# A graph attention stage: maxima from the slopes in SBUF, features and destination scores in one product, the last heads in two parts

## Chip, cores and metric

One core of one Trainium2 chip. The metric is the device time of one execution in microseconds, as the median of the runs.

## What is computed

128 nodes with 768 features pass a first graph layer (dense products, three message-passing rounds, attention over 8 heads of 96) and then a second layer, graph attention over 12 heads of 64. The change touches the second, which the reference gives per edge (`src`, `dst`, 2048 edges):

```python
hv = h.reshape(n, H, DIN)                       # n = 128, H = 12, DIN = DOUT = 64
ft = einsum('nhd,od->nho', hv, W)
a1, a2 = sum(ft * attn_l, -1), sum(ft * attn_r, -1)
e = leaky_relu(a1[src] + a2[dst], 0.2)
m = segment_max(e, dst);  w = exp(e - m[dst])
denom = segment_sum(w, dst)
alpha = w / maximum(denom[dst], 1e-16)
agg = segment_sum(alpha * ft[src], dst)
out = relu(agg + einsum('nhd,od->nho', hv, W_res))
return x + out
```

## The kernel before, in words

The edges become a dense 128x128 matrix of counts, `countT`, and a `mask` of -1e30 where no edge is. So each head has a dense 128x128 tile of scores with the destination on the partitions. The 768 features are six chunks of 128 (`C` = 6), each with two heads; `hT` holds the normalised input of the layer, transposed. Engines run their own programs, in the order in which the text lists them, and meet only in semaphores (`wait_ge`, `then_inc`); nothing reorders them. `link` makes VectorE wait for its own last instruction.

Most of the time before the last stage goes to fp32 products whose weights are streamed and split in a high part (ScalarE, `high`, L750) and a low part (VectorE, `low`, L991), three products for each tile (L358, L361, L367). `attention_constants` (L742) is put between two `high` of the second message-passing round; it fills the block-diagonal `wbd` of W and W_res, which GpSimd cleared at the start. VectorE fills `vlr`, the vectors W^T attn_l and W^T attn_r of each head (L1016).

The last stage, in the names of the code:

- `gat_scores(part)`, TensorE, for parts of 1, 1, 2 and 2 chunks (`Z_PARTS`, with the PSUM bank of the scores): for each chunk a product with 2 columns, the destination halves a2 (L635, bank of `A_BANKS`), then for each head a product of 128 columns (L640) that adds the source half a1 to the mask that lies in the bank already.
- VectorE: `a_out` copies the destination halves to `a_dst` (L1145); `maxima(part)` takes the negated maximum of the raw scores in PSUM (L1151); `shifts(g)` adds a_dst and applies the slope to it, two small instructions (L1159, L1161), which gives `nzm`, the negated maximum of e.
- ScalarE: `slopes(part)` computes leaky_relu(score + a_dst) into `zl`, one instruction per head (L880), and waits for the maximum of its part; `exp_weights(g)` takes exp(zl + nzm) into `w`, one per head (L888), in groups of four heads (`ZG`).
- TensorE: `gat_features(b)` multiplies two chunks by `wbd`, 256 columns (L653), which gives features and residual halves; VectorE or ScalarE copies both out (`features_out`, `residual_out`; L1167, L1173, L865, L871). `turn_weights(g)` transposes four heads of `w` (L670). `weigh(g)`, VectorE, multiplies by the counts (L1179). `gather(g)`, TensorE, multiplies by `ft` with a column of ones, so 65 columns per head (L683): sums and the denominator.
- VectorE: `weight_sums` (L1188), `reciprocals` (L1192), four `scaled_plus_residual` (L1197: sum times reciprocal plus residual, from PSUM) and one `result` (L1204: relu and + x1) for each group; SyncE then stores 256 columns.

Of the kernel before, what the change touches and what calls it, by code (L numbers as in the profile page):

```python
# [5 lines left out]
ALU = mybir.AluOpType  # L6
ACT = mybir.ActivationFunctionType
AX = mybir.AxisListType
# [30 lines left out]
NO_EDGE = 5e28  # L39
# [22 lines left out]
def build(nc, x, idx, ef, wstream, we, wo, biases, small_in, out):  # L62
    ctx = ExitStack()
    with ctx:
# [118 lines left out]
        lowest = sb("lowest", [128, NH1])  # L183
        shift = sb("shift", [128, NH1])
        ft = late([128, NH1, DH1 + 1])
        res = late([128, NH1, DH1])
# [44 lines left out]
        ft_psum, res_ready = sem("ft_psum"), sem("res_ready")  # L231
        ft_ready = [sem(f"ft_ready{g}") for g in range(NG)]
        lowest_ready, res0_ready = sem("lowest_ready"), sem("res0_ready")
# [29 lines left out]
        def features(b, t):  # L263

            return banks[1 + b][:].rearrange("p (c t h o) -> p c t h o", c=2, t=2, h=2)[:, :, t, :, :]
# [48 lines left out]
        def _(pool):  # L314
# [9 lines left out]
            nc.gpsimd.memset(wbd[:], 0.0).then_inc(wbd_zero, 1)  # L324
            nc.gpsimd.memset(vlr[:], 0.0).then_inc(wbd_zero, 1)
# [11 lines left out]
        def _(pe):  # L337
# [307 lines left out]
            def gat_features(b):  # L645

                if 1 + b == A_BANKS[3]:
                    pe.wait_ge(a_ready, 4)
                if 1 + b == Z_PARTS[1][2]:
                    pe.wait_ge(slope_ready, 2)  # L650
                    pe.wait_ge(nzm_ready, 1)
                for c in (2 * b, 2 * b + 1):
                    mm = pe.matmul(banks[1 + b][:, c % 2 * 256:c % 2 * 256 + 256], hT[:, c, :], wbd[:],  # L653
                                   start=True, stop=True)
                mm.then_inc(ft_psum, 1)
# [7 lines left out]
            xhat_turn(1 + L)  # L663
            for part in range(4):
                gat_scores(part)

            def turn_weights(g):
                pe.wait_ge(w_ready, g + 1)
                for h in range(ZG):
                    mm = pe.transpose(banks[T_BANKS[g]][:, h * 128:(h + 1) * 128], w[:, g * ZG + h, :], ident[:])  # L670
                mm.then_inc(wT_psum, 1)

            def gather(g):

                pe.wait_ge(wT_ready, g + 1)
                pe.wait_ge(ft_ready[g], 1)
                pe.wait_ge(ft_ones, 1)
                if g < 2:
                    pe.wait_ge(slope_ready, g + 3)
                    pe.wait_ge(nzm_ready, g + 2)  # L680
                for h in range(ZG):
                    hh = g * ZG + h
                    mm = pe.matmul(banks[S_BANKS[g]][:, h * (DH1 + 1):(h + 1) * (DH1 + 1)], wT[:, hh, :], ft[:, hh, :],  # L683
# [15 lines left out]
        @block.scalar  # L699
        def _(act):  # L700
# [36 lines left out]
            def attention_constants():  # L737

                act.wait_ge(wbd_zero, 1)
# [551 lines left out]
```

## Time and profile before

| | |
|---|---|
| median of 3 runs | 157.0 us (157.0 to 157.02) |
| profiled execution, its own time | 157.02 us |
| its span, first to last instruction | 155.2 us |
| PE (TensorE) busy | 145.5 us, 94% |
| DVE (VectorE) busy | 135.2 us, 87% |
| ACT (ScalarE) busy | 107.2 us, 69% |

Times of the trace are microseconds from the span's start. PE is the matmul of TensorE and PEld its weight load, which overlap; the ends of matmuls are modelled. A busy time is the union of what runs on an engine. Instructions of one engine can overlap in the trace, the next one starting before the last has written; so the distance between two starts says more of a long row of them than the duration of one. The chain of work is followed back from the last instruction, at each step to what released it. Names of tiles in shared memory stand under the name of the memory ("ring", "shared").

### The profile page before, as it was taken

To read this page: it belongs to the slowest core of one execution; us is meant where nothing else is said; L and a number is where in the kernel's file an instruction comes from. 1 tells how busy PE (TensorE), PEld (TensorE's weight loads), DVE (VectorE), ACT (ScalarE), POOL (GpSimd) and SP (SyncE) were. 2 spreads that over 40 slices of the span, in tenths; PEclk is the share of its full clock that TensorE was granted. 3 is DMA by queue.
4 is the path that set the end of the run, shared out by engine and by line. 5 is a ranking of instruction groups with operands and counts; after the bars stand their busy time and mean duration, and the time that the engine had idled before them with its cause. 6 is when DMAs were issued, how large, how long until landed. Compare 5 with 4: busy or idle time off the path is not lost.

```text
span 155.2 us, 2700 instructions
## 1 busy us (share of the span) xinstructions
PE 145.5 (94%) x1001; PEld 136.0 (88%) x1001; DVE 135.2 (87%) x243; ACT 107.2 (69%) x190; POOL 3.4 (2%) x15
## 2 busy tenths in 40 slices
PE   6989999999979999979999989999999999989970
PEld 6988999998959999959999977999999999869860
DVE  6987896999879999978999978999695997786794
ACT  3069614986596798769498759498697897457930
POOL 4000300000000000000000000000000000000000
PEclk9999999999999999999999999999999999999996
DMA  4999899999999999996878991284000000000001
GB/s 123 388 426 376 297 420 425 427 423 428 420 418 430 420 420 409 371 375 202 287 238 295 349 417 59 52 358 204 0 0 2 0 4 0 0 0 0 4 34 68
DMA packets 5858, 37.13 MB, mean 239 GB/s; under 512 B 1044, under 2 KB 1622, under 8 KB 2390
## 3 DMA queue, kind: packets, MB, share of 16 engines
q1 hardware_dynamic: 5625, 36.77, 60.0%
q10 hardware_dynamic: 221, 0.20, 0.4%
q8 instruction: 8, 0.13, 0.3%
q14 instruction: 4, 0.03, 0.1%
HBM read 36.52 MB, written 0.39 MB: 238 GB/s over the span
## 4 chain that ended last, share of the span: by engine, by line
PE 79%; DVE 17%; issue 2%; ACT 1%; DVEq 0%; ACTq 0%
PE bank L358 19%; PE bank L361 19%; PE bank L367 19%; DVE xhat L946 4%; PE bank L483 3%; DVE stats L936 2%; DVE shared L924 2%; PE bank L640 2%; PE bank L388 2%; PE bank L348 2%; PE bank L570 2%; PE bank L394 2%; DVE shared L955 2%; DVE ring L1197 2%; PE bank L405 1%
## 5 line engine op out<-in xcount | busy, mean ns | idle before, releaser
L991 DVE TENSOR_TENSOR w_lo<-ring,w_hi 128x1152 fp32r<-128x1152 f32 x52 | 68.9, 1352 | 2.2 <-ACT w_hi L750 2.1
L750 ACT CAST w_hi<-ring 128x1152 fp32r<-128x1152 f32 x52 | 58.8, 1159 | 8.5 <-PE bank L367 4.3
L358 PE MATMUL bank<-w_hi,aggT_hi 128*128 128x384 f32 x90 | 21.4, 345 | 0.0
L361 PE MATMUL bank<-w_lo,aggT_hi 128*128 128x384 f32 x90 | 20.7, 337 | 0.0
L367 PE MATMUL bank<-w_hi,aggT_lo 128*128 128x384 f32 x90 | 20.5, 342 | 0.0
L358 PE MATMUL bank<-w_hi,nodesT_hi 128*128 128x384 f32 x78 | 19.6, 358 | 0.1
L361 PE MATMUL bank<-w_lo,nodesT_hi 128*128 128x384 f32 x78 | 17.9, 337 | 0.0
L367 PE MATMUL bank<-w_hi,nodesT_lo 128*128 128x384 f32 x78 | 17.8, 336 | 0.0
L361 PEld LDWEIGHTS bank<-w_lo,aggT_hi 128*128 128x128 f32 x90 | 15.9, 188 | 0.4 <-DVE w_lo L991 0.4
L358 PEld LDWEIGHTS bank<-w_hi,aggT_hi 128*128 128x128 f32 x90 | 15.7, 188 | 0.6 <-ACT aggT_hi L716 0.5
L367 PEld LDWEIGHTS bank<-w_hi,aggT_lo 128*128 128x128 f32 x90 | 15.6, 188 | 0.1
L361 PEld LDWEIGHTS bank<-w_lo,nodesT_hi 128*128 128x128 f32 x78 | 13.8, 188 | 0.3 <-DVE w_lo L991 0.2
L367 PEld LDWEIGHTS bank<-w_hi,nodesT_lo 128*128 128x128 f32 x78 | 14.0, 188 | 0.0
L358 PEld LDWEIGHTS bank<-w_hi,nodesT_hi 128*128 128x128 f32 x78 | 13.3, 189 | 0.8 <-ACT nodesT_hi L808 0.4
L378 PE MATMUL bank<-ones 128*128 128x128 bf16 x124 | 9.7, 248 | 1.3 <-POOL ones L317 1.3
L378 PEld LDWEIGHTS bank<-ones 128*128 128x128 bf16 x124 | 9.2, 113 | 1.8 <-POOL ones L317 1.3
L706 ACT ACTIVATE std<-mv,eps 128x1 f32<-128x1 f32 x5 | 1.5, 294 | 13.4 <-DVE mv L939 13.4
L729 ACT CAST nodesT_hi<-bank 128x384 fp32r<-128x384 f32 x8 | 3.8, 479 | 9.6 <-PE bank L394 9.6
L388 PE MATMUL bank<-ident,xhat 128*128 128x128 f32 x30 | 6.1, 296 | 3.0 <-DVE xhat L946 2.2
L405 PE MATMUL bank<-shared 128*128 128x128 f32 x64 | 8.0, 278 | 0.4 <-DMA shared<-ef 0.4
L388 PEld LDWEIGHTS bank<-ident,xhat 128*128 128x128 f32 x30 | 3.2, 140 | 5.8 <-DVE xhat L946 5.6
L405 PEld LDWEIGHTS bank<-shared 128*128 128x128 f32 x64 | 7.5, 192 | 0.6 <-issue 0.6
(136 smaller groups left out, 205.2 us busy)
## 6 DMA issues: line engine op xcount, KB each, us to landing
ring<-wstream SPq DMA_DIRECT2D x26, 1152.0 KB, 9.9
ring<-wo SPq DMA_DIRECT2D x1, 2304.0 KB, 8.5
shared<-ef SPq DMA_DIRECT2D x4, 512.0 KB, 6.5
we_sb<-we SPq DMA_DIRECT2D x1, 768.0 KB, 5.0
x_sb<-x SPq DMA_DIRECT2D x1, 384.0 KB, 5.3
out<-ring SPq DMA_DIRECT2D x3, 128.0 KB, 1.7
small<-small_in ACTq DMA_DIRECT2D x1, 161.0 KB, 4.6
brow<-bias_p SPq DMA_DIRECT2D x6, 6.0 KB
```

The source lines that it names most:

```text
L348: pe.matmul(bank[:, 0:HF], pick[:, p // 32, :], brow[:, c + at:c + at + HF], start=start, stop=False)
L358: pe.matmul(bank[:, 0:HF], his[i], w_hi[:, js, i, :], start=start and i == 0, stop=False)
L361: pe.matmul(bank[:, 0:HF], his[i], w_lo[:, js, i, :], start=False, stop=False)
L367: mm = pe.matmul(bank[:, 0:HF], los[i], w_hi[:, j % JSLOTS, i, :], start=False, stop=stop and i == JU - 1)
L378: pe.matmul(banks[bank][:, 0:128], ones[:], ones[:], start=True, stop=True)
L388: mm = pe.transpose(turned(n, c)[1], xhat[:, c * 128:(c + 1) * 128], ident[:])
L405: mm = pe.matmul(banks[k][:, 0:128], ef_sb[:, j, k * 128:(k + 1) * 128], oh_dst[:, j, :], start=j == 0, stop=j == ET - 1)
L483: mm = pe.matmul(banks[6 + half][:, c % HC * 128:(c % HC + 1) * 128], nodes[:, c * 128:(c + 1) * 128], mixT[:], start=True, stop=True)
L729: nc.scalar.copy(nodesT_hi[:, half * HC:(half + 1) * HC, :], bank3(4 + half, HC)).then_inc(nodesT_hi_ready, 1)
L750: nc.scalar.copy(w_hi[:, j % JSLOTS, :, :], ring[:, g % SLOTS, part * JU:(part + 1) * JU, :]).then_inc(hi_ready, 1)
L946: V.tensor_scalar(xhat[:, a * 128:b * 128], halves[half][:, at:at + (b - a) * 128], mv[:, 0:1], rstd[:, 0:1], ALU.subtract, ALU.mult).then ...
L991: V.tensor_tensor(w_lo[:, j % JSLOTS, :, :], ring[:, g % SLOTS, part * JU:(part + 1) * JU, :], w_hi[:, j % JSLOTS, :, :].bitcast(F32), ALU ...
```

## The change

- GpSimd clears three tiles (`w_ft` of 6 x 130 columns, `v_src`, `w_res`) for two; ScalarE's `attention_constants` makes four copies for two: the feature half of W is written six times side by side in `w_ft`, W_res once in `w_res`. VectorE writes the destination vectors as columns 129 and 130 of each chunk of `w_ft`.
- `gat_scores`: the product with 2 columns becomes one with 130, which gives features and destination halves in one. `gat_features` goes; `residuals` computes W_res's half alone, 128 columns for each chunk, in two parts, and leaves it in PSUM.
- Slopes wait for scores and a_dst alone. `maxima` reads the slopes in SBUF, in five pieces (heads 0-1, 2-3, 4-7, 8-9, 10-11), and gives `nzm` at once; `shifts` goes.
- Features of the first eight heads are copied out by VectorE between the `a_out` and `maxima`, those of the last four by ScalarE after its exponentials.
- The groups of transposes, weighing and gather are 4, 4, 2 and 2 heads.
- The tail of a group: ScalarE multiplies the sums by the reciprocals (`scale`, one instruction per head) into `y`, VectorE adds the residual from PSUM (`add_residual`, 256 columns) and takes the result as before. The last two parts share one reciprocal.

The core of the diff:

```diff
@@ -27,8 +27,11 @@
-T_BANKS, S_BANKS = (4, 5, 6), (7, 0, 4)
 A_BANKS = (3, 4, 5, 1)
+W_PARTS = ((0, 4, 3, 7), (4, 8, 4, 3), (8, 10, 5, 4), (10, 12, 0, 5))
+R_BANKS = ((6, 0), (2, 4))
+MAXIMA = ((0, 2), (2, 4), (4, 8), (8, 10), (10, 12))
+FW = 2 * DH1 + 2
...
@@ -177,13 +179,11 @@
-wbd = sb("wbd", [128, 2, 128])
-vlr = sb("vlr", [128, C * 2 * NH1])
+w_ft = sb("w_ft", [128, C, FW])
+w_res = sb("w_res", [128, 128])
+v_src = sb("v_src", [128, NH1])
...
+def features(part):
+    a, b, _ = Z_PARTS[part]
+    return banks[A_BANKS[part]][:, 0:FW * (b - a)].rearrange("p (c f) -> p c f", f=FW)[:, :, 0:2 * DH1].rearrange(
+        "p c (h o) -> p c h o", h=2)
...
@@ -321,8 +322,9 @@
-    nc.gpsimd.memset(wbd[:], 0.0).then_inc(wbd_zero, 1)
-    nc.gpsimd.memset(vlr[:], 0.0).then_inc(wbd_zero, 1)
+    nc.gpsimd.memset(w_ft[:], 0.0).then_inc(wbd_zero, 1)
+    nc.gpsimd.memset(v_src[:], 0.0).then_inc(wbd_zero, 1)
+    nc.gpsimd.memset(w_res[:], 0.0).then_inc(wbd_zero, 1)
...
@@ -631,28 +633,24 @@
         a, b, bank = Z_PARTS[part]
         for c in range(a, b):
             pe.wait_ge(*((h_first, c + 1) if c < HC else (h_rest, 1)))
-            at = c * 2 * NH1 + NH1 + 2 * c
-            mm = pe.matmul(banks[A_BANKS[part]][:, 2 * (c - a):2 * (c - a) + 2], hT[:, c, :], vlr[:, at:at + 2],
+            mm = pe.matmul(banks[A_BANKS[part]][:, FW * (c - a):FW * (c - a + 1)], hT[:, c, :], w_ft[:, c, :],
                            start=True, stop=True)
         mm.then_inc(a_psum, 1)
         for c in range(a, b):
             for h in (2 * c, 2 * c + 1):
                 mm = pe.matmul(bank3(bank, ZG)[:, h - 2 * a, :],
-                               vlr[:, c * 2 * NH1 + h:c * 2 * NH1 + h + 1].to_broadcast([128, 128]), hT[:, c, :],
+                               v_src[:, h:h + 1].to_broadcast([128, 128]), hT[:, c, :],
                                start=False, stop=h == 2 * b - 1)
         mm.then_inc(z_psum, 1)
-    def gat_features(b):
...
+    def residuals(i):
+        bank, first = R_BANKS[i]
+        pe.wait_ge(slope_ready, i + 1)
+        for c in range(first, min(C, first + 4)):
+            mm = pe.matmul(banks[bank][:, (c - first) * 128:(c - first + 1) * 128], hT[:, c, :], w_res[:],
                            start=True, stop=True)
...
+        mm.then_inc(res_psum, 1)
     keep_warm(3, REST)
     pe.wait_ge(identb_ready, 1)
@@ -661,39 +659,43 @@
             pe.wait_ge(x1_ready, Z_PARTS[part][2] - 5)
         edge_mask(part)
     xhat_turn(1 + L)
+    pe.wait_ge(wbd_ready, 4)
     for part in range(4):
         gat_scores(part)
-    def turn_weights(g):
...
+    def turn_weights(part):
+        a, b, bank, _ = W_PARTS[part]
+        pe.wait_ge(w_ready, part + 1)
+        if part < 3:
+            pe.wait_ge(ft_ready, part + 1)
+        for h in range(a, b):
+            mm = pe.transpose(banks[bank][:, (h - a) * 128:(h - a + 1) * 128], w[:, h, :], ident[:])
         mm.then_inc(wT_psum, 1)
-    def gather(g):
...
+    def gather(part):
+        a, b, _, bank = W_PARTS[part]
+        pe.wait_ge(wT_ready, part + 1)
+        pe.wait_ge(*((ft_ready, part + 2) if part < 2 else (ft_last, 1)))
         pe.wait_ge(ft_ones, 1)
...
+        if part == 0:
+            pe.wait_ge(slope_ready, 3)
+        for h in range(a, b):
+            mm = pe.matmul(banks[bank][:, (h - a) * (DH1 + 1):(h - a + 1) * (DH1 + 1)], wT[:, h, :], ft[:, h, :],
                            start=True, stop=True)
         mm.then_inc(gagg_psum, 1)
-    pe.wait_ge(wbd_ready, 2)
-    gat_features(0)
     turn_weights(0)
-    gat_features(1)
+    residuals(0)
     gather(0)
     turn_weights(1)
-    gat_features(2)
     turn_weights(2)
+    residuals(1)
+    turn_weights(3)
     gather(1)
     gather(2)
+    gather(3)
 @block.scalar
@@ -736,10 +738,11 @@
     def attention_constants():
...
+        act.wait_ge(wbd_zero, 3)
         for half in range(2):
             rs = slice(half * DH1, (half + 1) * DH1)
...
+            nc.scalar.copy(w_ft[rs, :, rs], wt2[rs, 0, :].unsqueeze(1).to_broadcast([DH1, C, DH1])).then_inc(wbd_ready, 1)
+            nc.scalar.copy(w_res[rs, rs], wt2[rs, 1, :]).then_inc(wbd_ready, 1)
     def high(j):
@@ -859,45 +862,50 @@
     act.wait_ge(xhatT_psum, pieces_before(2 + L))
     nc.scalar.activation(hT[:, HC:C, :], bank3(PIECES[1 + L][2][2], HC), ACT.Relu).then_inc(h_rest, 1)
-    def features_out(b):
...
-    def residual_out(b):
...
-    def slopes(part):
+    def slopes(part, first=0, last=2 * C):
         a, b, bank = Z_PARTS[part]
...
         act.wait_ge(a_ready, part + 1)
...
+        act.wait_ge(z_psum, part + 1)
+        for h in range(max(2 * a, first), min(2 * b, last)):
             ins = nc.scalar.activation(zl[:, h, :], bank3(bank, ZG)[:, h - 2 * a, :], ACT.Prelu,
                                        bias=a_dst[:, h:h + 1], alpha=SLOPE)
         ins.then_inc(slope_ready, 1)
-    def exp_weights(g):
...
+    def exp_weights(i):
+        a, b = MAXIMA[i]
+        act.wait_ge(nzm_ready, i + 1)
+        for h in range(a, b):
             ins = nc.scalar.activation(w[:, h, :], zl[:, h, :], ACT.Exp, bias=nzm[:, h:h + 1])
...
+        if i > 0:
+            ins.then_inc(w_ready, 1)
+    def scale(part):
+        a, b, _, bank = W_PARTS[part]
+        act.wait_ge(rden_ready, min(part, 2) + 1)
+        for h in range(a, b):
+            at = (h - a) * (DH1 + 1)
+            ins = nc.scalar.activation(y[:, h * DH1:(h + 1) * DH1], banks[bank][:, at:at + DH1], ACT.Copy,
+                                       scale=rden[:, h:h + 1])
+        ins.then_inc(scaled, 1)
     slopes(0)
     slopes(1)
     exp_weights(0)
+    exp_weights(1)
     slopes(2)
-    exp_weights(1)
-    slopes(3)
+    slopes(3, last=10)
+    slopes(3, first=10)
     exp_weights(2)
-    features_out(2)
-    residual_out(1)
-    residual_out(2)
+    exp_weights(3)
+    exp_weights(4)
+    nc.scalar.copy(ft[:, 8:12, 0:DH1].rearrange("p (c h) o -> p c h o", c=2), features(3)).then_inc(ft_last, 1)
+    scale(0)
+    scale(1)
+    scale(2)
+    scale(3)
 @block.vector
@@ -1008,12 +1016,12 @@
     dve.wait_ge(vlr_psum, 1)
     V.tensor_copy(degree[:], banks[7][:, 128:256]).then_inc(count_ready, 1)
     V.tensor_scalar(mask[:], banks[7][:, 0:128], 0.0, MASKED, ALU.is_equal, ALU.mult).then_inc(count_ready, 1)
...
+    dve.wait_ge(wbd_zero, 3)
     for half in range(2):
         rs = slice(half * DH1, (half + 1) * DH1)
         for t in range(2):
             o = half + NH1 * t
...
+            V.tensor_copy(v_src[rs, half:NH1:2] if t == 0 else w_ft[rs, :, 2 * DH1 + half],
                           banks[7][rs, 256 + o:256 + o + 11:2]).then_inc(vlr_ready, 1)
     low(3)
     dve.wait_ge(count_ready, 2)
@@ -1142,62 +1150,52 @@
         a, b, bank = Z_PARTS[part]
         dve.wait_ge(a_psum, part + 1)
...
-    def maxima(part):
...
-    def shifts(g):
...
-        link(V.scalar_tensor_tensor(out=shift[:, hs], in0=lowest[:, hs], scalar=NO_EDGE, in1=a_dst[:, hs],
...
-    def features_out(b):
...
-    def residual_out(b):
...
-    def weigh(g):
...
-    def sums_of(g):
...
-    def weight_sums(g):
...
-    def reciprocals(g):
...
-    def scaled_plus_residual(g):
...
+        V.tensor_copy(a_dst[:, 2 * a:2 * b].rearrange("p (c t) -> p c t", t=2),
+                      banks[A_BANKS[part]][:, 0:FW * (b - a)].rearrange("p (c f) -> p c f", f=FW)[:, :, 2 * DH1:FW]
+                      ).then_inc(a_ready, 1)
+    def maxima(i):
+        a, b = MAXIMA[i]
+        dve.wait_ge(slope_ready, i + 1)
+        V.tensor_reduce(nzm[:, a:b], zl[:, a:b, :], AX.X, ALU.max, negate=True).then_inc(nzm_ready, 1)
+    def features_out(part):
+        a, b, _ = Z_PARTS[part]
+        V.tensor_copy(ft[:, 2 * a:2 * b, 0:DH1].rearrange("p (c h) o -> p c h o", c=b - a),
+                      features(part)).then_inc(ft_ready, 1)
+    def weigh(part):
+        a, b, bank, _ = W_PARTS[part]
+        dve.wait_ge(wT_psum, part + 1)
+        V.tensor_tensor(wT[:, a:b, :], bank3(bank, b - a),
+                        countT[:].unsqueeze(1).to_broadcast([128, b - a, 128]), ALU.mult).then_inc(wT_ready, 1)
+    def sums_of(part):
+        a, b, _, bank = W_PARTS[part]
+        return banks[bank][:, 0:(b - a) * (DH1 + 1)].rearrange("p (h o) -> p h o", h=b - a)
+    def weight_sums(part):
+        a, b = W_PARTS[part][0:2]
+        dve.wait_ge(gagg_psum, part + 1)
+        return V.tensor_scalar(den[:, a:b], sums_of(part)[:, :, DH1], 1e-16, None, ALU.max)
+    def reciprocals(a, b):
+        V.reciprocal(rden[:, a:b], den[:, a:b]).then_inc(rden_ready, 1)
+    def residual(a, b):
+        i = 0 if b <= 2 * R_BANKS[1][1] else 1
+        bank, first = R_BANKS[i]
+        dve.wait_ge(res_psum, i + 1)
+        return banks[bank][:, (a - 2 * first) * DH1:(b - 2 * first) * DH1]
+    def add_residual(g):
+        cs = slice(g * ZG * DH1, (g + 1) * ZG * DH1)
+        dve.wait_ge(scaled, g + 1 if g < 2 else 4)
+        link(V.tensor_tensor(y[:, cs], y[:, cs], residual(g * ZG, (g + 1) * ZG), ALU.add))
     def result(g):
         cs = slice(g * ZG * DH1, (g + 1) * ZG * DH1)
@@ -1205,38 +1203,33 @@
                                in1=x1[:, cs], op0=ALU.max, op1=ALU.add).then_inc(y_ready, 1)
     a_out(0)
+    features_out(0)
+    a_out(1)
     maxima(0)
-    a_out(1)
+    features_out(1)
     maxima(1)
-    shifts(0)
     a_out(2)
+    features_out(2)
+    a_out(3)
     maxima(2)
-    a_out(3)
-    shifts(1)
+    weigh(0)
     maxima(3)
-    shifts(2)
-    features_out(0)
-    weigh(0)
-    features_out(1)
-    residual_out(0)
+    maxima(4)
+    link(weight_sums(0))
+    reciprocals(0, 4)
     weigh(1)
-    link(weight_sums(0))
-    link(reciprocals(0))
...
-    link(scaled_plus_residual(0))
     weigh(2)
+    weigh(3)
+    add_residual(0)
+    link(weight_sums(1))
+    reciprocals(4, 8)
     result(0)
-    link(weight_sums(1))
-    link(reciprocals(1))
...
+    link(weight_sums(2))
+    link(weight_sums(3))
+    reciprocals(8, 12)
+    add_residual(1)
     result(1)
...
-    link(reciprocals(2))
-    link(scaled_plus_residual(2))
+    add_residual(2)
     result(2)
```

## Rows read from the trace of the kernel before

**Rows 1.** The page, part 4: shares of the chain by engine.
```profile
PE 79%; DVE 17%; issue 2%; ACT 1%; DVEq 0%; ACTq 0%
```

**Rows 2.** Chain in order of time: start us, us, engine, what, line, count.
```profile
139.49 0.55 PE bank L640 x4
...
142.05 0.34 PE bank L635 x4
142.40 1.00 PE bank L640 x8
143.39 0.87 PE bank L653 x4
...
145.56 1.05 PE bank L683 x8
146.61 0.46 PE bank L670 x4
...
151.78 0.87 DVE ring L1197 x4
...
152.67 0.42 DVE ring L1204
```

**Rows 3.** The page, part 6: DMA issues, KB each, us to landing.
```profile
out<-ring SPq DMA_DIRECT2D x3, 128.0 KB, 1.7
```

**Rows 4.** Timeline of ScalarE, 143.2 to 149 us: start us, us, engine, line, operation.
```profile
143.11 1.11 ACT L880 ACTIVATE shared<-bank,a_dst 128x128 f32<-128x128 f32 x4
...
146.70 1.28 ACT L888 ACTIVATE shared<-shared,nzm 128x128 f32<-128x128 f32 x4
147.96 0.37 ACT L865 COPY ring<-bank 128x256 f32<-128x256 f32 x1
```

**Rows 5.** Table of stretches: us, busy (instructions) of each engine, clock, DMA.
```profile
143.30:147.10 3.80, 3.80 (x26) 3.24 (x26) 2.72 (x8) 3.62 (x14) 0.00 (x0) 1.00 0.02 4
```

**Rows 6.** Groups by shape, 137.5 to 156 us: busy us, mean ns | idle before.
```profile
L888 ACT ACTIVATE shared<-shared,nzm 128x128 f32<-128x128 f32 x12 | 3.8, 390 | 0.3
...
L880 ACT ACTIVATE shared<-bank,a_dst 128x128 f32<-128x128 f32 x12 | 3.5, 357 | 0.7 <-DVE lowest L1151 0.6
...
L1179 DVE TENSOR_TENSOR ring<-bank,countT 128x512 f32<-128x512 f32 x3 | 2.1, 688 | 0.8 <-PE bank L670 0.7
...
L1151 DVE TENSOR_REDUCE lowest<-bank 128x4 f32<-128x512 f32 x2 | 1.4, 692 | 0.7 <-PE bank L640 0.7
...
L1151 DVE TENSOR_REDUCE lowest<-bank 128x2 f32<-128x256 f32 x2 | 0.8, 424 | 0.6 <-PE bank L640 0.6
```

**Rows 7.** Timeline of VectorE, 149.9 to 152 us: weight sums and reciprocal.
```profile
149.93 0.15 DVE L1188 TENSOR_SCALAR den<-bank 128x4 f32<-128x4 f32 x1
150.12 0.18 DVE L1192 RECIPROCAL rden<-den 128x4 f32<-128x4 f32 x1
```

**Rows 8.** Timeline of ScalarE, 120.8 to 122.8 us: 64-column copies from PSUM.
```profile
121.20 0.23 ACT L822 COPY shared<-bank 128x64 f32<-128x64 f32 x1
121.30 0.24 ACT L823 COPY shared<-bank 128x64 f32<-128x64 f32 x1
```

**Rows 9.** Timeline of ScalarE, 7 to 17 and 70 to 80 us: activations out of PSUM.
```profile
11.67 1.12 ACT L714 ACTIVATE hT<-bank 128x128 f32<-128x128 f32 x6
...
69.94 2.20 ACT L716 ACTIVATE hT<-bank,small 128x128 f32<-128x128 f32 x6
```

**Rows 10.** Timeline of all engines, 54 to 64 us, around the constants' copies.
```profile
56.64 0.92 ACT L735 CAST aggT_hi<-xhat 128x384 fp32r<-128x384 f32 x2
...
57.46 0.61 ACT L742 COPY wbd<-small 64x128 f32<-64x128 f32 x2
...
58.10 3.29 ACT L750 CAST w_hi<-ring 128x1152 fp32r<-128x1152 f32 x3
...
60.37 3.89 DVE L991 TENSOR_TENSOR w_lo<-ring,w_hi 128x1152 fp32r<-128x1152 f32 x3
```

**Rows 11.** Timeline of GpSimd over the span: clearing the block-diagonal tile.
```profile
1.91 0.31 POOL L324 MEMSET wbd<- 128x256 f32 x1
```

More of the change, by code:

```diff
@@ L38 @@
 MASKED = -1e30
-NO_EDGE = 5e28
 JU = 3
@@ L230, in build @@
         h_first, h_rest = sem("h_first"), sem("h_rest")
-        ft_psum, res_ready = sem("ft_psum"), sem("res_ready")
-        ft_ready = [sem(f"ft_ready{g}") for g in range(NG)]
-        lowest_ready, res0_ready = sem("lowest_ready"), sem("res0_ready")
+        res_psum, ft_ready, ft_last = sem("res_psum"), sem("ft_ready"), sem("ft_last")
+        scaled, rden_ready = sem("scaled"), sem("rden_ready")
         z_psum, slope_ready, nzm_ready, w_ready = sem("z_psum"), sem("slope_ready"), sem("nzm_ready"), sem("w_ready")
@@ L860, in _ @@
             nc.scalar.activation(hT[:, HC:C, :], bank3(PIECES[1 + L][2][2], HC), ACT.Relu).then_inc(h_rest, 1)
-            def features_out(b):
-                act.wait_ge(ft_psum, b + 1)
-                nc.scalar.copy(ft[:, 4 * b:4 * b + 4, 0:DH1].rearrange("p (c h) o -> p c h o", c=2),
-                               features(b, 0)).then_inc(ft_ready[b], 1)
-            def residual_out(b):
-                act.wait_ge(ft_ready[b], 1)
-                nc.scalar.copy(res[:, 4 * b:4 * b + 4, :].rearrange("p (c h) o -> p c h o", c=2),
-                               features(b, 1)).then_inc(res_ready, 1)
-            def slopes(part):
+            def slopes(part, first=0, last=2 * C):
                 a, b, bank = Z_PARTS[part]
-                act.wait_ge(lowest_ready, part + 1)
                 act.wait_ge(a_ready, part + 1)
-                for h in range(2 * a, 2 * b):
+                act.wait_ge(z_psum, part + 1)
+                for h in range(max(2 * a, first), min(2 * b, last)):
                     ins = nc.scalar.activation(zl[:, h, :], bank3(bank, ZG)[:, h - 2 * a, :], ACT.Prelu,
@@ L882, in slopes @@
                 ins.then_inc(slope_ready, 1)
-            def exp_weights(g):
-                act.wait_ge(nzm_ready, g + 1)
-                act.wait_ge(slope_ready, g + 2)
-                for h in range(g * ZG, (g + 1) * ZG):
+            def exp_weights(i):
+                a, b = MAXIMA[i]
+                act.wait_ge(nzm_ready, i + 1)
+                for h in range(a, b):
                     ins = nc.scalar.activation(w[:, h, :], zl[:, h, :], ACT.Exp, bias=nzm[:, h:h + 1])
-                ins.then_inc(w_ready, 1)
+                if i > 0:
[8 more added lines that the diff above has]
+                ins.then_inc(scaled, 1)
             slopes(0)
@@ L1144, in a_out @@
                 dve.wait_ge(a_psum, part + 1)
-                V.tensor_copy(a_dst[:, 2 * a:2 * b], banks[A_BANKS[part]][:, 0:2 * (b - a)]).then_inc(a_ready, 1)
-            def maxima(part):
-                a, b, bank = Z_PARTS[part]
-                dve.wait_ge(z_psum, part + 1)
-                V.tensor_reduce(lowest[:, 2 * a:2 * b], bank3(bank, 2 * (b - a)), AX.X, ALU.max,
-                                negate=True).then_inc(lowest_ready, 1)
-            def shifts(g):
-                hs = slice(g * ZG, (g + 1) * ZG)
-                dve.wait_ge(lowest_ready, g + 2)
-                dve.wait_ge(a_ready, g + 2)
-                link(V.scalar_tensor_tensor(out=shift[:, hs], in0=lowest[:, hs], scalar=NO_EDGE, in1=a_dst[:, hs],
-                                            op0=ALU.min, op1=ALU.subtract))
-                V.scalar_tensor_tensor(out=nzm[:, hs], in0=shift[:, hs], scalar=SLOPE, in1=shift[:, hs],
-                                       op0=ALU.mult, op1=ALU.min).then_inc(nzm_ready, 1)
@@ L1190, in reciprocals @@
-            def reciprocals(g):
-                hs = slice(g * ZG, (g + 1) * ZG)
-                return V.reciprocal(rden[:, hs], den[:, hs])
-            def scaled_plus_residual(g):
-                for h in range(ZG):
-                    hh = g * ZG + h
-                    ins = V.scalar_tensor_tensor(out=y[:, hh * DH1:(hh + 1) * DH1], in0=sums_of(g)[:, h, 0:DH1],
-                                                 scalar=rden[:, hh:hh + 1], in1=res[:, hh, :],
-                                                 op0=ALU.mult, op1=ALU.add)
-                return ins
+                V.tensor_copy(a_dst[:, 2 * a:2 * b].rearrange("p (c t) -> p c t", t=2),
+                              banks[A_BANKS[part]][:, 0:FW * (b - a)].rearrange("p (c f) -> p c f", f=FW)[:, :, 2 * DH1:FW]
+                              ).then_inc(a_ready, 1)
```

49 lines of the change are left out of this document (removed).

## The prediction

> **What bounds the kernel now.** I read the shares of the chain first: TensorE holds 79% of it and VectorE 17% [rows 1]. The change touches only the last stage and two small preparations, so the chain in order of time from 139.4 us on comes next. It runs unbroken through TensorE (scores, features, transposes, gather) until the second group's transposes at 146.6 us, then through VectorE to the last result, which starts at 152.67 us [rows 2]. After it, a store of 1.7 us closes the span of 155.2 us [rows 3]. Then comes ScalarE's timeline in the same stretch: slopes and exponentials alternate, and the last group's weights are ready only at 146.70 + 1.28 = 147.98 us [rows 4]. From 143.3 to 147.1 us TensorE is busy for 3.80 of 3.80 us, ScalarE for 3.62 and VectorE for 2.72 [rows 5]. So the engines are nearly full here and hand work to each other; what counts is the order in which the last pieces arrive, and busy shares don't decide it.
>
> The profiled execution took 157.02 us, 1.82 us more than its span; the median of the runs is 157.0 us, the same within 0.02. I work in the times of that execution and carry the 1.82 us along. About 0.2%, 0.3 us, is what a measurement here can tell from no change.
>
> **Part 1, TensorE.** The gain comes from here. An fp32 product shows as two records. Such a pair costs 0.34 / 2 = 0.17 us with 2 columns (L635), 1.00 / 4 = 0.25 us with 128 (L640), 0.87 / 2 = 0.435 us with 256 (L653), and 1.05 / 4 = 0.26 us with 65 (L683) [rows 2]. The new product has 130 columns, which no row has. Its bounds are the 128-column and the 256-column pair, 0.25 and 0.435; I take 0.26, as 130 is two columns from the nearer row. Against the 2-column pair that adds 0.09 us in each of six chunks: the last scores, whose record now ends at 143.40, end 0.54 us later, at 143.94 us. Removed are six feature pairs, 6 x 0.435 = 2.6 us; added are six residual pairs of 128 columns, 1.5 us. Net TensorE does 2.6 - 1.5 - 0.5 = 0.6 us less, and what it drops stood on the chain. The numbers of gathers and transposes stay. The granted clock was full in this stretch [rows 5], and the new order leaves TensorE no longer pause, so I cost nothing for the clock.
>
> **Part 2, maxima and slopes.** Slopes no longer wait for a maximum of the raw scores; a maximum now waits for the slopes. Prices: slopes follow each other every 0.25 us ((1.11 - 0.36) / 3), exponentials every 0.30 ((1.28 - 0.39) / 3) [rows 4, 6]; a maximum takes 0.69 us for 512 columns and 0.42 for 256, a weighing of four heads 0.69 [rows 6]. The maxima's source moves from PSUM to SBUF. The rows show no reduction from SBUF; it could be a little below or above, and I keep 0.69 and 0.42 with 0.1 to either side. The six shift instructions go, all on VectorE beside other work.
> Walked through: the first scores, which now end at 139.49 + 0.55 = 140.04 [rows 2], end at 140.13, and the second at 140.89. Slopes 0 run 140.17 to 140.79, slopes 1 140.93 to 141.55. Maxima 0 are ready at 141.25, maxima 1 at about 142.0. Exponentials 0 start at 141.47, exponentials 1 at 142.06, and the first weights are ready at 142.75, long before TensorE wants them. Slopes 2 run 142.65 to 143.77. Slopes 3 wait for the last scores until 143.98, 0.3 us of idle ScalarE. The four slopes and eight exponentials behind them cost 4 x 0.25 + 8 x 0.30 = 3.4 us plus the end of the last: weights of heads 4 to 7 at 146.28, of 8 and 9 at 146.87, of 10 and 11 at 147.46. That is 0.5 us before the present 147.98, and the last transposes are of two heads, not four.
> VectorE: the third maximum runs 143.81 to 144.5, then the first weighing (its transposes end at 144.4) to 145.2, then maxima 3 and 4 to 146.0, which ScalarE wants at 146.2 and 146.8. What the added wait holds back: the third maximum waits for slopes 2, the first weighing is queued behind it, and TensorE's gather 0 waits for that. Residuals 0 end at 145.31, so the slack is only 0.1 us.
> TensorE then: gather 0 to 146.36, transposes 1 to 146.8 (four heads, 0.46 [rows 2]), transposes 2 to 147.12, residuals 1 to 147.64, transposes 3 to 147.86, gathers 1, 2 and 3 (eight heads, 2.1 us) to 149.96, and by the modelled end of the record 150.02. The weighings lie before 148.4, beside it. ScalarE copies the features of the last four heads behind its exponentials by 147.74 (0.37 us [rows 4]); gather 2 asks for them at 148.9.
>
> **Part 3, the tail.** Now four scaled-plus-residual steps (0.87 us) and a result (0.42) follow the last reciprocal [rows 2]. After the change, the last weight sums and reciprocal (0.15 and 0.18 us; with the hand-overs 0.37 [rows 7]) run from 150.06 to 150.43, and then four VectorE instructions of 256 columns remain: add 1, result 1, add 2, result 2. I price each at 0.43, the result row's 0.42 [rows 2] with a hand-over; an add out of PSUM has no row, and 0.35 to 0.5 bounds it. That ends at 152.2 us.
> ScalarE's new scales run beside it. The trace has copies of 64 columns out of PSUM that start 0.10 us apart [rows 8], but none with a factor read per partition. What such an operand costs shows in two rows: six activations without one take 1.12 us, six with two of them 2.20, so one adds 1.08 / 12 = 0.09 us [rows 9]. A scale is then 0.10 + 0.09 = 0.19 us; the bounds are 0.10 (the copy) and 2.20 / 6 = 0.37 (two operands and twice the columns). With a pace p, scale 0 starts at 147.63, add 0 ends at 148.2 + 4p, and scale 1 starts 0.4 us after the later of that and the end of gather 1 (148.97). The twelve scales in that chain make the last result end at about 149.6 + 12p. At 0.19 that is 151.9, below VectorE's own 152.2, so VectorE decides; from p = 0.22 on ScalarE does.
> The rows put a 64-column copy at 0.10 us and an operand at 0.09 [rows 8, 9]. The Trainium skill ("ScalarE: Activation LUTs", the section What ACT_TABLE_LOAD costs) has 186 ns plus 0.833 ns per column for an activation with immediates, about 93 ns for each per-partition operand, and an overlap of about 93 ns between neighbours. On the operand the trace agrees; with the page's base a scale would be an estimated 0.24 us apart, and by that the sum would be 152.5 us, 0.3 later than mine.
>
> **Part 4, early in the kernel.** ScalarE's copies of the constants grow from two (0.61 us) to four: two of 384 elements (the cast rows of that width, 0.46 each) and two of 64 (0.2 [rows 8]), 1.3 us, so 0.7 more. The conversion behind them starts at 58.8, not 58.10, and its first tile is done at 60.0; VectorE takes that up at 60.37 [rows 10]. So it is hidden with 0.4 us left; without that cover it costs up to the 0.7. GpSimd clears three times what its row of 0.31 us at 1.9 us clears [rows 11], long before ScalarE fills those tiles at 57 us [rows 10]. Both zero.
>
> **Sum.** The last result ends at 152.67 + 0.42 = 153.09 now and at 152.2 after, 0.87 us less. The store behind it is the same. 157.02 - 0.87 = 156.15 us.
>
> **Rivals.**
> A, the forecast: 156.15, within 156.0 to 156.4. Chance 0.62.
> B, ScalarE's scales become the end of the chain, at a pace of 0.22 to 0.28. For it: no row has the operation, and a slope, with one operand and 128 columns, costs 0.25. Against: a scale has half the columns. At 0.25 the end is 149.6 + 3.0 = 152.6, so 156.5; range 156.4 to 156.75. Chance 0.12.
> C, the same at a pace over 0.29: there 149.6 + 12p passes the present 153.09, and the kernel is slower. At 0.37, 154.0 and 157.95 us. It would decide in the tail, where scales wait for a reciprocal that is queued behind an add that waits for scales. Against it: one operand, not two. Chance 0.06.
> D, the wide product costs what 256 columns cost, 0.17 us more per chunk and 1.05 in all, passed on by slopes 3: 153.25, so 157.2 us. The turning point is 0.26 + 0.87 / 6 = 0.405 us a pair. Against: 65 and 128 columns cost the same within 0.01, so nothing jumps there. Chance 0.05.
> E, the hand-overs between VectorE and ScalarE cost more than walked: slopes 2 lie behind exponentials 1, these behind maxima 1, these behind slopes 1, and the third maximum keeps the first weighing back. Beyond the 0.1 us of slack a delay moves gather 0 and all behind it. For it: a delay of 0.1 us at each of five hand-overs would do. With 0.4 to 0.7 us lost: 156.55 to 156.85. Chance 0.10.
> F, more is won: reductions from SBUF are cheaper, adds at 0.35; 155.7 to 156.0. Chance 0.05.
>
> **How the numbers follow.** The predicted time is A's. The range takes A, B, most of E and half of F: 155.85 to 156.8; C, D and the rest stay out, 0.15. Faster by over 0.2% (below 156.7): A, F, most of B, none of E's upper part: 0.78. Within 0.2%: the rest of B and E, 0.11. Slower: C and D, 0.11.
>
> **What would show it.** Right: 130-column pairs start 0.26 us after the one before; TensorE's last scores end near 143.9; ScalarE's last exponential near 147.5; TensorE nearly without idle time from 139 to 150; scales 0.19 apart; the last result starts near 151.8, with no idle VectorE ahead of add 2. Wrong: TensorE idle ahead of gather 0, released by the weighing (E); add 2 released by the last scale after much idle time (B, C); scores ending after 144.5 (D); new idle time around 60 us on TensorE (part 4). The forecast fails most easily if several of the 0.1 us slacks are used up at once.

## The result, and the profile after

The changed kernel takes 155.63 us (median of 4 runs, 155.56 to 155.71) against 157.01 us for the kernel before on the same chip: a ratio of 0.9906, 95% interval 0.9893 to 0.9918, so 1.4 us less. The forecast was 0.87 us less, 156.15 us, with a range from 155.85; the direction was right and the size too small, outside the range.

The page of the changed kernel, its head and the shares of the chain, where [rows 1] stood before:

```profile
span 153.9 us, 2700 instructions
...
PE 143.6 (93%) x1001; PEld 135.1 (88%) x1001; DVE 133.1 (87%) x231; ACT 109.6 (71%) x202; POOL 3.8 (2%) x16
...
PE 75%; DVE 14%; ACT 7%; issue 2%; ACTq 0%; DVEq 0%
```

TensorE is busy 1.9 us less, VectorE 2.1 us less, and ScalarE, 2.4 us more, has come onto the chain. Its chain in order of time (start us, us, what), where [rows 2] stood:

```profile
138.13 1.26 PE bank L390 x6
139.39 0.23 PE bank L636 x2
139.62 0.46 PE bank L641 x4
...
140.16 0.62 ACT shared L871 x2
...
142.64 0.83 ACT shared L871 x4
...
144.70 2.31 ACT shared L880 x8
147.01 0.26 ACT ring L904
147.27 0.84 ACT ring L890 x4
...
148.14 0.43 DVE ring L1198
...
149.00 1.20 ACT ring L890 x5
...
150.84 0.43 DVE ring L1198
...
151.30 0.42 DVE ring L1202
```

Before, TensorE carried the chain from 138 to 147 us. Now it leaves TensorE at 140.1 us with the first scores and stays on ScalarE through slopes (L871), exponentials (L880), the copy of the last features (L904) and the first scales (L890) until 148.1 us. The last result starts at 151.30 us, before at 152.67 [rows 2], 1.37 us earlier: the whole gain lies ahead of it. The transposes of xhat start at 138.13 us, and in the chain of the kernel before at 138.11, so nothing was won or lost before the last stage:

```profile
138.11 1.26 PE bank L388 x6
```

The timeline of all engines of the changed kernel (start us, us, engine, line, operation, idle before):

```profile
140.46 0.53 PEld L636 LDWEIGHTS bank<-w_ft,hT 128*128 128x128 f32 x4
...
141.80 0.53 PEld L636 LDWEIGHTS bank<-w_ft,hT 128*128 128x128 f32 x4
...
142.36 1.05 PE L641 MATMUL bank<-hT,v_src 128*128 128x128 f32 x8
...
143.70 0.69 DVE L1161 TENSOR_REDUCE nzm<-shared 128x4 f32<-128x512 f32 x1 [0.97 <-ACT shared L871]
...
145.03 1.11 PE L685 MATMUL bank<-ring 128*128 128x65 f32 x8 [0.29 <-DVE ring L1173]
...
147.42 1.94 PE L685 MATMUL bank<-ring 128*128 128x65 f32 x16
```

Here is the forecast's main error. The third part takes 141.80 - 140.46 = 1.34 us for its 12 records, four of them with 130 columns. Before, with 2 columns, the chain gave it 0.34 + 1.00 = 1.34 us too [rows 2]. The last scores end at 142.36 + 1.05 = 143.41 us: the wide product cost nothing, where the forecast had put 0.54 us. The last gather ends at 147.42 + 1.94 = 149.36, forecast 150.02.

The preparation around 58 us, from the same view of the stretch 54 to 64 us, where [rows 10] stood:

```profile
58.84 4.33 ACT L753 CAST w_hi<-ring 128x1152 fp32r<-128x1152 f32 x4
...
60.38 3.88 DVE L999 TENSOR_TENSOR w_lo<-ring,w_hi 128x1152 fp32r<-128x1152 f32 x3
```

ScalarE's conversions start 0.74 us later than before, as forecast, and VectorE's work behind them at 60.38 for 60.37: hidden.

### The profile page after: what moved, and what is told of

It reads as the page before. It is cut to its first block, busy times and chain, and to the rows that moved or that the text cites. A ratio compares the mean times of both kernels' runs of the same rounds, so it can differ in the third digit from the quotient of the medians.

```text
span 153.9 us, 2700 instructions
## 1 busy us (share of the span) xinstructions
PE 143.6 (93%) x1001; PEld 135.1 (88%) x1001; DVE 133.1 (87%) x231; ACT 109.6 (71%) x202; POOL 3.8 (2%) x16
## 4 chain that ended last, share of the span: by engine, by line
PE 75%; DVE 14%; ACT 7%; issue 2%; ACTq 0%; DVEq 0%
PE bank L360 19%; PE bank L363 19%; PE bank L369 19%; DVE xhat L954 4%; PE bank L485 3%; ACT shared L880 2%; DVE stats L944 2%; DVE shared L932 2%; ACT shared L871 2%; PE bank L390 2%; PE bank L350 2%; PE bank L572 2%; PE bank L396 2%; DVE shared L963 2%; ACT ring L890 2%
```

## The experiments

All medians; each ratio is against the kernel before on the same chip (157.05 to 157.12 us there). For comparison, the changed kernel has 0.9906 (0.9893 to 0.9918). Where an interval overlaps that one, as those of imm_scale and no_bias do, the difference in time alone is not clear of noise, and the reading rests on the trace.

| kernel | us | ratio (95% interval) |
|---|---|---|
| cols2 | 155.64 | 0.9902 (0.9883 to 0.9920) |
| cols194 | 156.31 | 0.9948 (0.9929 to 0.9967) |
| cols256 | 156.92 | 0.9985 (0.9974 to 0.9997) |
| split_product | 156.95 | 0.9986 (0.9974 to 0.9997) |
| dve_scales | 156.43 | 0.9962 (0.9949 to 0.9974) |
| three_parts | 156.19 | 0.9943 (0.9930 to 0.9955) |
| raw_maxima | 156.33 | 0.9953 (0.9940 to 0.9967) |
| imm_scale | 155.48 | 0.9900 (0.9886 to 0.9913) |
| few_residuals | 155.90 | 0.9920 (0.9905 to 0.9935) |
| no_bias | 155.38 | 0.9891 (0.9876 to 0.9905) |
| features_dve | 155.68 | 0.9907 (0.9891 to 0.9924) |
| features_dve_pool0 | 155.69 | 0.9909 (0.9894 to 0.9924) |

### What a column costs: 2, 130, 194 and 256

Theory T: up to some width the weight load sets the pace of the records, and columns are free. Rival R: each column has the forecast's price.

```diff
-                    mm = pe.matmul(banks[A_BANKS[part]][:, FW * (c - a):FW * (c - a + 1)], hT[:, c, :], w_ft[:, c, :],
-                                   start=True, stop=True)
+                    mm = pe.matmul(banks[A_BANKS[part]][:, FW * (c - a) + 2 * DH1:FW * (c - a + 1)], hT[:, c, :],
+                                   w_ft[:, c, 2 * DH1:FW], start=True, stop=True)
```

> The changed kernel with the product of the destination scores cut back from 130 to 2 columns (features are left out, so their tiles hold old data; every instruction count stays). Theory T, the weight load sets the pace: records follow each other every 0.11 us whether they have 2 or 130 columns, the scores end where they end now (143.4) and the time stays at 155.6 us within 0.1. Rival R, each column has the price of the forecast (0.17 us a pair at 2 columns, 0.26 at 130): scores end 0.5 us earlier, 155.1 us.

155.64 us, as T has it: the columns are free. The chain of cols2 in order of time, against 139.39 and 139.62 in that of the changed kernel:

```profile
139.36 0.12 PE bank L636 x2
139.48 0.57 PE bank L641 x4
```

The narrow pair seems to cost 0.12 us here and the wide one 0.23, but the pair and the four records behind it take 0.69 us in both. The chain splits this sum by the modelled ends of the records. The weight loads, compared from start to start, follow each other alike with 2 columns and with 130 (timeline of cols2, against 140.46 and 141.80 above):

```profile
140.43 0.53 PEld L636 LDWEIGHTS bank<-w_ft,hT 128*128 128x128 f32 x4
...
141.77 0.53 PEld L636 LDWEIGHTS bank<-w_ft,hT 128*128 128x128 f32 x4
```

1.34 us for 12 records again, 0.112 us each. That the columns are free is shown; that the weight load is what sets this pace fits, but no run varies the stationary operand, so it is not shown.

```diff
-FW = 2 * DH1 + 2
+FW = 194
```

and the same with 256; `a_out` then reads columns 128 and 129 of each chunk.

> The changed kernel with that product widened from 130 to 194 columns (64 columns of zeros more per chunk). T: a record costs the larger of 0.112 us and 0.85 ns per column, so 0.165 us: 12 x 0.053 = 0.6 us more up to the last scores, 156.2 us. R: the line between 0.25 us at 128 and 0.435 at 256 gives 0.09 us a pair, 0.55 in all, 156.2 us. This run gives the slope; it doesn't tell them apart.

> The same with 256 columns (126 of zeros). T: 0.2175 us a record, 12 x 0.105 = 1.27 us more, 156.9 us. R: 6 x 0.18 = 1.1 us more, 156.7 us. Rival D of the forecast priced exactly this for 130 columns; it shows what that would have cost.

156.31 and 156.92 us. Chain of cols194:

```profile
139.44 0.33 PE bank L636 x2
139.77 0.44 PE bank L641 x4
```

Chain of cols256:

```profile
139.37 0.43 PE bank L636 x2
139.81 0.45 PE bank L641 x4
```

By the chain a record costs 0.33 / 2 = 0.165 us with 194 columns and 0.43 / 2 = 0.215 with 256, so about 0.85 ns a column. Start to start gives the same: the weight loads of the third part and of the fourth are 1.55 us apart with 194 columns (140.72 and 142.27) and 1.76 with 256, here in the timeline of cols256:

```profile
140.86 0.73 PEld L636 LDWEIGHTS bank<-w_ft,hT 128*128 128x128 f32 x4
...
142.62 0.73 PEld L636 LDWEIGHTS bank<-w_ft,hT 128*128 128x128 f32 x4
```

Without the eight narrower records at 0.112 us that leaves 0.163 and 0.216 for one of the four wide ones. Since 130 x 0.85 ns = 0.11 us, the flat price and the price by columns meet near 130. Four records of 128 columns take 0.44 us in these chains, so 0.11 each and not the 0.125 that the forecast read from [rows 2]. A 256-column pair, which rival D had put at 1.05 us more in all, costs 1.3: nearly the whole gain.

### The product split in two

```diff
-                    mm = pe.matmul(banks[A_BANKS[part]][:, FW * (c - a):FW * (c - a + 1)], hT[:, c, :], w_ft[:, c, :],
-                                   start=True, stop=True)
+                    pe.matmul(banks[A_BANKS[part]][:, FW * (c - a) + 2 * DH1:FW * (c - a + 1)], hT[:, c, :],
+                              w_ft[:, c, 2 * DH1:FW], start=True, stop=True)
+                    mm = pe.matmul(banks[A_BANKS[part]][:, FW * (c - a):FW * (c - a) + 2 * DH1], hT[:, c, :],
+                                   w_ft[:, c, 0:2 * DH1], start=True, stop=True)
```

> The changed kernel with the 130 columns as two products in the same place, one of 2 and one of 128 columns, which undoes the merging alone. T: 12 records more at 0.112 us each, 1.35 us later scores and 156.9 us. R: 6 x 0.17 = 1.0 us, 156.6 us.

156.95 us, where T had 156.9 and R 156.6. Its chain:

```profile
139.40 0.12 PE bank L636 x2
139.52 0.33 PE bank L638 x2
139.85 0.45 PE bank L643 x4
```

Two records more take 0.12 + 0.33 - 0.23 = 0.22 us, six times 1.3. The same columns in one more product cost 1.3 us; in one product they cost nothing.

### ScalarE's scales undone

```diff
+            for i, (a, b) in enumerate(((0, 8), (8, 12))):
+                act.wait_ge(res_psum, i + 1)
+                nc.scalar.copy(res[:, a * DH1:b * DH1], banks[R_BANKS[i][0]][:, 0:(b - a) * DH1]).then_inc(scaled, 1)
...
-                link(V.tensor_tensor(y[:, cs], y[:, cs], residual(g * ZG, (g + 1) * ZG), ALU.add))
+                for h in range(g * ZG, (g + 1) * ZG):
...
+                    ins = V.scalar_tensor_tensor(out=y[:, h * DH1:(h + 1) * DH1],
...
+                                                 scalar=rden[:, h:h + 1], in1=res[:, h * DH1:(h + 1) * DH1],
+                                                 op0=ALU.mult, op1=ALU.add)
```

> The changed kernel with ScalarE's scales undone: ScalarE copies the residuals to SBUF behind its last exponentials (two copies) and VectorE multiplies and adds in one instruction per head, as before the change. Theory T (from the trace after: VectorE has no idle time of note behind 148.1 us): four such steps at 0.87 us in place of an add of 0.43 at three places, of which all three lie on VectorE's run to the end: 1.1 to 1.3 us more, 156.7 to 156.9 us. Rival S, ScalarE's scales are themselves what ends last, so taking them away costs little: 155.6 to 155.9 us.

156.43 us, 0.80 more; nearer to T, but under it. Timeline of its VectorE at the end:

```profile
150.01 0.85 DVE L1201 SCALAR_TENSOR_TENSOR ring<-bank,rden,ring 128x64 f32<-128x64 f32 x4
...
151.24 0.85 DVE L1201 SCALAR_TENSOR_TENSOR ring<-bank,rden,ring 128x64 f32<-128x64 f32 x4
152.13 0.42 DVE L1209 SCALAR_TENSOR_TENSOR ring<-ring 128x256 f32<-128x256 f32 x1
```

Each of the three steps takes 0.85 us, where an add takes 0.42, but only two of them tell. The second step starts at 150.01, the second add of the changed kernel at 149.96: there VectorE waits for the last gathers and for the scales ahead of it, and here this slack hides the longer first step. The last result starts 152.13 - 151.30 = 0.83 us later.

### The last four heads in one part

```diff
-W_PARTS = ((0, 4, 3, 7), (4, 8, 4, 3), (8, 10, 5, 4), (10, 12, 0, 5))
+W_PARTS = ((0, 4, 3, 7), (4, 8, 4, 3), (8, 12, 5, 4))
-MAXIMA = ((0, 2), (2, 4), (4, 8), (8, 10), (10, 12))
+MAXIMA = ((0, 2), (2, 4), (4, 8), (8, 12))
```

and one call of each step for them.

> The changed kernel with the last four heads in one part again (one maximum of 512 columns, one group of exponentials, transposes, weighing, gather and scales). T: ScalarE's exponentials end at the same time, and the last transposes and weighing of four heads begin only then, 0.1 to 0.2 us more, against one weight sum less: 155.6 to 155.8 us. Rival: the split is what lets the last gather start early, half of the last group's 1.2 us of exponentials: 156.0 us or more.

156.19 us, 0.56 more, as the rival had it; T missed. Its timeline:

```profile
147.13 0.66 PE L673 MATMUL bank<-ident,shared 128*128 128x128 f32 x4 [0.48 <-ACT shared L878]
...
148.07 1.90 PE L685 MATMUL bank<-ring 128*128 128x65 f32 x16
```

TensorE's order is fixed: gather 1 stands behind the last transposes and the residuals. With four heads in the last part it waits 0.48 us for ScalarE's last exponential, turns all four heads after it, and has the last residuals still to do; the gathers start at 148.07, not 147.42. As I read it, what the split is worth lies less in the shorter last part than in the gathers queued behind it.

### Maxima of the raw scores, with shifts

```diff
-                act.wait_ge(z_psum, part + 1)
+                act.wait_ge(lowest_ready, part + 1)
...
-                dve.wait_ge(slope_ready, i + 1)
-                V.tensor_reduce(nzm[:, a:b], zl[:, a:b, :], AX.X, ALU.max, negate=True).then_inc(nzm_ready, 1)
+                dve.wait_ge(z_psum, part + 1)
+                V.tensor_reduce(lowest[:, 2 * a:2 * b], bank3(bank, 2 * (b - a)), AX.X, ALU.max,
+                                negate=True).then_inc(lowest_ready, 1)
```

with `shifts` as before the change, and features copied out in other gaps of VectorE.

> The changed kernel with maxima of the raw scores in PSUM and the shifts, as before the change; slopes wait for the maximum of their part again. T: ScalarE, which the trace after shows without a pause from 140.2 to 148.1 us, starts its slopes 0.4 us later and is held at each part: 0.3 to 0.6 us more, 155.9 to 156.2 us. Rival: the pauses are made up, since the exponentials need no maximum behind the slopes; within 0.1 us of 155.6.

156.33 us, 0.70 more, a little over T's range. Its timeline:

```profile
140.66 1.29 ACT L874 ACTIVATE shared<-bank,a_dst 128x128 f32<-128x128 f32 x4 [0.70 <-DVE a_dst L1157]
...
145.29 2.45 ACT L884 ACTIVATE shared<-shared,nzm 128x128 f32<-128x128 f32 x8
```

The slopes start 0.50 us later (140.16 in the changed kernel) and the last eight exponentials 0.75 us later (144.54): the waits on ScalarE are what the change took out here.

### The price of the operand

```diff
-                                               scale=rden[:, h:h + 1])
+                                               scale=0.5)
```

> The changed kernel with a constant 0.5 in place of the per-partition reciprocal as the scales' factor (the output is not normalised). The operand's price: scales follow each other every 0.11 us and not 0.205. T, VectorE ends the tail by itself (add, result, add, result behind the last reciprocal): 155.55 to 155.65 us. S, the scales end it: they end 0.7 us earlier, 0.3 to 0.4 us less, 155.25 us.

155.48 us, 0.15 less, between T and S. Timeline of its ScalarE and VectorE:

```profile
147.17 0.60 ACT L890 ACTIVATE ring<-bank 128x64 f32<-128x64 f32 x4
...
151.05 0.42 DVE L1202 SCALAR_TENSOR_TENSOR ring<-ring 128x256 f32<-128x256 f32 x1
```

And the same four scales in the changed kernel's timeline:

```profile
147.13 0.97 ACT L890 ACTIVATE ring<-bank,rden 128x64 f32<-128x64 f32 x4
```

0.37 us for four, so the operand costs 0.09 us each, as forecast. On the chain four scales with it take 0.84 us, 0.21 each, which leaves 0.12 without it (forecast 0.10). Eight scales in the tail are 0.7 us cheaper together, and the last result starts only 0.25 us earlier, at 151.05 for 151.30. The chain of imm_scale shows what ends last instead, TensorE's last gathers:

```profile
147.63 1.80 PE bank L685 x16
```

In the Trainium skill ("ScalarE: Activation LUTs", What ACT_TABLE_LOAD costs) a per-partition operand adds about 93 ns, and the trace agrees with 0.09 us. By that section's base and overlap a scale would be an estimated 0.24 us apart from the next, where the trace has 0.21.

### Less work for TensorE

```diff
-                for c in range(first, min(C, first + 4)):
+                for c in range(first, first + 1):
```

> The changed kernel with two of the six residual products (one chunk for each part; the other four are left out and their residuals hold old data), so TensorE does 0.9 us less between its first transposes and its last. Theory A, ScalarE's slopes and exponentials set the time from 140.2 to 147.0 us and TensorE waits in between: the time stays within 0.1 us of 155.6. Rival, the forecast's own reading that TensorE is the path there: 0.6 to 0.9 us less, 154.7 to 155.0 us.

155.90 us: far from the rival's 154.7 to 155.0, but also above theory A's 155.5 to 155.7. Timeline of all engines, and the summary of its stores:

```profile
145.06 1.11 PE L685 MATMUL bank<-ring 128*128 128x65 f32 x8 [0.96 <-DVE ring L1173]
...
151.32 0.42 DVE L1202 SCALAR_TENSOR_TENSOR ring<-ring 128x256 f32<-128x256 f32 x1
```

```profile
L310 SPq DMA_DIRECT2D out<-ring x3: 343/348/586, 149.3 to 151.8; - x3
```

TensorE's idle time ahead of gather 0 grew from 0.29 to 0.96 us, and the last result starts at 151.32 for 151.30. So in the changed kernel TensorE doesn't set the time up to its last transposes. The 0.3 us more in this execution lie behind the last result: one store took 0.586 us to issue and not 0.35. The runs went from 155.61 to 155.97; why the issue was long was not followed.

### Less work for ScalarE

```diff
-                                               bias=a_dst[:, h:h + 1], alpha=SLOPE)
+                                               alpha=SLOPE)
```

> The changed kernel with the twelve slopes taken without their per-partition operand (the destination half isn't added), which makes each about 0.09 us cheaper on ScalarE and leaves TensorE's and VectorE's work alone. Theory A: the first groups only wait longer for scores; four slopes lie behind the last scores and four before them on ScalarE's unbroken run, 0.35 to 0.7 us less, 154.9 to 155.3 us. Rival, TensorE or VectorE set the time: within 0.1 us of 155.6.

155.38 us, 0.25 less, where A had 0.35 to 0.7. Timeline:

```profile
140.31 0.45 ACT L871 ACTIVATE shared<-bank 128x128 f32<-128x128 f32 x2 [0.24 <-PE bank L641]
...
143.66 0.79 ACT L871 ACTIVATE shared<-bank 128x128 f32<-128x128 f32 x4 [0.40 <-PE bank L641]
...
151.05 0.43 DVE L1202 SCALAR_TENSOR_TENSOR ring<-ring 128x256 f32<-128x256 f32 x1
```

This execution reached its first slopes 0.15 us later than that of the changed kernel (140.31 for 140.16); counted from there, the last result comes 10.74 us later and not 11.14, so the stage is 0.40 us shorter. ScalarE now waits 0.40 us for the last scores, so only the cheapening of the last four slopes comes through; what lay ahead is held by TensorE's scores. In the changed kernel the scores end at 143.41 and the slopes on them start at 143.54, 0.13 us later, so whatever shortens ScalarE's run meets the scores.

### Two attempts to go further

```diff
             a_out(3)
+            features_out(3)
             maxima(2)
```

in place of ScalarE's copy; and with it the first result on GpSimd (`tensor_scalar` with the maximum, `tensor_tensor` for the sum).

> The changed kernel with the last features copied out by VectorE in its idle 0.97 us before the third maximum (0.42 us) and not by ScalarE behind its last exponential (0.26 us on its run). Theory A: scales 0 start 0.26 us earlier, but the first add is then held by the weighings until 148.05 and not by the scales until 148.14: 0.1 us less, 155.5 us. Rival: ScalarE's whole 0.26 us comes through, 155.35 us; or the copy delays the third maximum, 155.7 or more.

> The same, and the first result on GpSimd in two instructions (maximum with zero, then the sum with x1) beside VectorE. Theory A: the last reciprocal is 0.1 us earlier, as the last gather now ends right before it: 155.4 us. Rival: GpSimd and VectorE disturb each other in SBUF, and the tail is no shorter: 155.5 to 155.7 us.

155.68 and 155.69 us, no better than the change, and both theories A missed. Timeline of features_dve:

```profile
148.03 0.41 DVE L1197 TENSOR_TENSOR ring<-ring,bank 128x256 f32<-128x256 f32 x1
148.65 0.16 DVE L1182 TENSOR_SCALAR den<-bank 128x4 f32<-128x4 f32 x1 [0.21 <-PE bank L685]
```

The first add is 0.11 us earlier, and VectorE then waits 0.21 us for gather 1. That was the wait right behind; the theory named the weighings and missed it. With GpSimd the weight sums of the last part still start when the last gather ends, with 0.36 us of idle VectorE ahead of them (timeline of features_dve_pool0, 148 to 150 us):

```profile
148.48 0.85 POOL L340 TENSOR_SCALAR ring<-ring 128x256 f32<-128x256 f32 x1 [23.54 <-DVE ring L1204]
...
149.41 0.72 POOL L342 TENSOR_TENSOR ring<-ring 128x256 f32<-128x256 f32 x1
149.49 0.16 DVE L1189 TENSOR_SCALAR den<-bank 128x2 f32<-128x2 f32 x1 [0.36 <-PE bank L692]
```

No run that still computes the whole layer beats the changed kernel.

## Why the prediction was wrong in size

- **Part 1, the step that failed**: "Against the 2-column pair that adds 0.09 us in each of six chunks: the last scores [...] end 0.54 us later, at 143.94 us." They end at 143.41. The 0.17 us for 2 columns was read from the chain, which divides 1.34 us for 12 records by modelled ends; the true pair is 0.22 us with 2 columns and with 130. cols2 shows it in time (155.64 for 155.63), cols194 and cols256 show from where columns cost. The term was 0.54 and measured 0, and by itself it is more than the 0.30 us between the forecast and the lower end of its range. That 156.15 - 0.54 = 155.61 comes so near to 155.63 is in part luck, as two smaller errors nearly cancel. The last gathers were priced by the same reading, 0.26 us a pair and 2.16 us up to their end; they took 1.94 (149.36 - 147.42), 0.22 less. The tail, from the end of the last gather to the end of the last result, was put at 152.2 - 150.02 = 2.18 us and took 151.72 - 149.36 = 2.36, 0.18 more.
- **TensorE as the path**: right of the kernel before, wrong of the kernel after. The walk had 0.3 us of idle ScalarE ahead of the last slopes, which came of the 0.54. Without it ScalarE runs through, and the chain goes by ScalarE. TensorE was forecast nearly without idle time from 139 to 150 us; it is busy for 10.08 of these 11 us, and few_residuals shows that up to its last transposes it has time to spare. Its last gathers stay close behind: in imm_scale they end last. "The gain comes from here" is therefore too narrow: raw_maxima and dve_scales lose 0.70 and 0.80 us of the 1.38 by themselves, three_parts 0.56, split_product 1.32. These sum to 3.38, far more than 1.38. As I read it, each undone part lets one engine fall behind and hides the others' gains; no run undoes two parts at once.
- **Part 2**: prices held. A reduction of 512 columns from SBUF took 0.69 us (143.70 in the timeline above), as from PSUM [rows 6]. Eight exponentials took 2.31 us on the chain, 0.29 apart, priced at 0.30. The last weights were ready at 147.01, forecast 147.46, by the same term. The thin spot named there is real: TensorE waits 0.29 us for the first weighing (rival E's place), and the chain doesn't pass there.
- **Part 3**: VectorE was forecast to decide, with scales at 0.19 us. They took 0.21, as the base was 0.12 and not 0.10, and add 2 starts at 150.84, when the last scale and result 1 both end: a tie. Adds took 0.42 us, priced at 0.43. Scales at 0.22 to 0.37, rivals B and C, didn't occur.
- **Part 4**: hidden, with the times forecast (58.84, 60.38).
- **The range**: rival F had the side, but for other causes (cheaper reductions, shorter adds), none of which came. The bound that was missing is a pair that costs nothing more: the price was bounded from the 128-column pair up, and the row that it replaced, the 2-column pair, was taken as exact. The new pair was also put too high, at 0.26 for 0.22, as the 128-column row was read from the chain too.

## What to carry to other kernels

The marginal cost of an operation is a difference of two prices, and both need bounds: take them from start to start over a whole repeating group, as the division within a chain by modelled ends can show 0.17 us where 0.22 is spent. Here fp32 products could take in another product with the same stationary operand for nothing, as long as they stayed at 130 columns or below; by 194 they paid. Where, as here, three engines hand on to each other within 0.1 to 0.3 us, undoing one part can cost from two fifths to nearly the whole of the gain, and improving one brings a fraction.

## What the runs showed of the hardware

An fp32 product with a 128 x 128 stationary operand is two records; one takes 0.112 us with 2, 128 and 130 columns, 0.165 with 194 and 0.215 with 256, at a granted clock of 1.00 (the level of 2.4 GHz) from 139 to 150 us in each of these runs. The forecast had not expected the flat part to reach down to 2 columns. It is not a fixed price of any record: 16 bf16 records of the same shape, in the changed kernel's timeline and also at 1.00, follow each other every (1.07 - 0.22) / 15 = 0.057 us, with 0.22 us for the last of them by itself:

```profile
13.25 1.07 PE L502 MATMUL bank<-shared 128*128 128x128 bf16 x16 [0.26 <-DVE shared L963]
```

The Trainium skill ("TensorE: Matmul & The Clock Gate", section LDWEIGHTS) puts a weight load at the columns of the stationary operand divided by 1.2 GHz, an estimated 0.107 us for 128. The fp32 trace's 0.112 is near it, and by this rule, with the weight load setting the pace at 2 columns as at 130, the term would have been zero.

A per-partition factor on ScalarE costs 0.09 us on a 64-column instruction, which without it starts 0.12 us after the one before. In features_dve_pool0 GpSimd took 0.85 and 0.72 us for the two 128 x 256 steps of the result, where VectorE does both in one of 0.42.
